# Position table, embedding fetches and recurrence tables moved in a token tower on one core

**Profile.** One profiled execution on the slowest core, in us unless ns is written; L12 is line 12 of the kernel. 1 busy time (PEld: TensorE's weight loads), 2 busy tenths in 40 slices (PEclk: granted clock), 3 DMA queues, 4 the chain that ended last, 5 costly groups with the idle time before them and its releaser, 6 DMA issues. The chain is left out here.

```text
span 3087.6 us, 60607 instructions
## 1 busy us (share of the span) xinstructions
PE 2925.8 (95%) x19562; PEld 2255.0 (73%) x19562; DVE 2225.2 (72%) x7474; ACT 2115.3 (69%) x6298; POOL 1704.7 (55%) x2809
## 2 busy tenths in 40 slices
PE   5899999999999999999999999999999599999999
PEld 3676776777777777777777777776677277777778
DVE  4777777788878888878787888888886355555554
ACT  3666666777777777777777777776676366666664
POOL 5677777666766666666766666666666211101010
PEclk9999999999999999999999999999999699999999
DMA  2000000000000000000000000000000100000000
GB/s 61 8 7 8 8 7 7 5 1 22 1 2 1 1 1 2 22 2 1 2 1 2 1 1 1 1 1 2 1 1 1 28 4 8 8 8 8 8 8 11
DMA packets 23130, 21.16 MB, mean 7 GB/s; under 512 B 3754, under 2 KB 19746, under 8 KB 22818
## 3 DMA queue, kind: packets, MB, share of 16 engines
q1 hardware_dynamic: 20770, 13.10, 1.5%
q0 software_dynamic: 2048, 4.20, 0.9%
HBM read 13.09 MB, written 4.19 MB: 6 GB/s over the span
## 5 line engine op out<-in xcount | busy, mean ns | idle before, releaser
L443 POOL TENSOR_SCALAR lay_probs<-lay_probs,lay_inverse 128x256 f32<-128x256 f32 (+1 forms) x2048 | 889.4, 455 | 681.9 <-DVE lay_inverse L708 666.2
L896 ACT ACTIVATE lay_probs<-lay_probs,lay_least 128x256 f32<-128x256 f32 (+1 forms) x2048 | 903.4, 442 | 466.2 <-DVE lay_least L699 466.1
L699 DVE CUSTOM_DVE_ANT_0 lay_probs<-lay_ps_unit,lay_mask 128x256 f32<-128x256 f32 (+1 forms) x2048 | 589.9, 353 | 58.3 <-PE lay_ps_unit L506 56.6
L713 DVE COPY lay_probsT<-lay_ps_unit 128x512 f32<-128x512 f32 x512 | 351.4, 687 | 182.3 <-PE lay_ps_unit L531 179.9
L506 PEld LDWEIGHTS lay_ps_unit<-lay_K,lay_Q 64*128 64x128 f32 x4096 | 334.6, 187 | 129.7 <-issue 91.8
L506 PE MATMUL lay_ps_unit<-lay_K,lay_Q 64*128 64x256 f32 (+1 forms) x4096 | 409.3, 338 | 12.1 <-DVE lay_probsT L713 12.1
L896 ACT ACTIVATION_READ_ACCUMULATOR lay_probs<-lay_probs,lay_least 128x1 f32 x2048 | 382.6, 187 | 0.0
L433 POOL TENSOR_TENSOR lay_hidden_lo<-lay_hidden,lay_hidden_hi 128x512 fp32r<-128x512 f32 x256 | 324.3, 1287 | 22.3 <-ACT lay_hidden_hi L889 22.3
L409 POOL TENSOR_TENSOR lay_O_lo<-lay_O,lay_O_hi 128x512 fp32r<-128x512 f32 x256 | 330.2, 1290 | 0.7 <-ACT lay_O_hi L918 0.7
L550 PE MATMUL lay_ps_head<-lay_probsT,lay_V 128*64 128x256 f32 x2048 | 324.9, 396 | 0.9 <-DVE lay_probsT L713 0.9
L1375 PEld LDWEIGHTS fus_ps_y<-all_expert_w,fus_hidden 128*128 128x128 f32 x2048 | 266.5, 191 | 20.5
(11 more groups left out here) (279 smaller groups left out, 6437.3 us busy)
## 6 DMA issues: line engine op xcount, KB each, us to landing
out<-fus_total SPq DMA_DIRECT2D x16, 256.0 KB, 2.3
first_raw<-in_L_tok_W SPq DMA_DIRECT2D x8, 256.0 KB, 4.8
first_raw_q<-in_L_tok_Wq SPq DMA_DIRECT2D x4, 256.0 KB, 2.7
first_raw_k<-in_L_tok_Wk SPq DMA_DIRECT2D x4, 256.0 KB, 3.0
first_raw_v<-in_L_tok_Wv SPq DMA_DIRECT2D x4, 256.0 KB, 3.8
first_raw_o<-in_L_tok_Wo SPq DMA_DIRECT2D x4, 256.0 KB, 4.6
all_expert_w<-in_L_ffn_w SPq DMA_DIRECT2D x1, 1024.0 KB, 5.3
all_expert_w<-in_L_ffn_w SPq DMA_DIRECT2D x8, 128.0 KB, 4.7
```

What stands on the lines that cost most here:

```text
L443: gp.tensor_scalar(probs[k % 2][:, a:b], probs[k % 2][:, a:b], inverse[k % 2][:, q:q + 1], 1.0, ALU.mult, ALU.mult)\
L699: dve.tensor_tensor_reduce(out=probs[k % 2][:, a:b], in0=unit_ps[k % 2][h][:, own:own + width], in1=mask[:, 2 * P - width:2 * P], scale=SC ...
L713: dve.tensor_copy(probsT[k % 2][:, 0:4 * P], unit_ps[k % 2][0][:, :]).then_inc(turned_out[0], 1)
L896: act.activation(own, own, ACT.Exp, bias=least[k % 2][:, q:q + 1], scale=-1.0, accum_out=sums[k % 2][:, q:q + 1]).then_inc(exped, 1)
```

**Old kernel.**

| what | us |
|---|---|
| median of 3 runs (lowest, highest) | 3085.84 (3085.26, 3086.33) |
| profiled execution, its time and its span | 3089.49, 3087.6 |
| TensorE busy (share of the span) | 2925.8 (95%) |
| VectorE, ScalarE, GpSimd busy | 2225.2, 2115.3, 1704.7 |
| layers stage, start to last result | 25.04 to 2399.5 |
| VectorE, one 128x128 addition out of a PSUM bank (line 155) | 0.29 |
| GpSimd, two 128x128 position additions (line 424) | 0.86 to 0.88 |

**Computes.**

```python
h = emb[x] + pos[:s][None]                       # x: 32 x 256 tokens, 128 wide
for each of 4 layers:                            # 8 heads of 64, causal softmax
    h = h + attention(h) @ wo + bo
    h = h + relu(h @ w1 + b1) @ w2 + b2
r = layernorm(h)
u = layernorm(r) * ln_w + ln_b
xg, v = split(u @ W_in.T)
Be = (conv(v, 5 taps) + conv_b) @ (B * exp(gamma_log)).T
Lam = exp(-exp(nu_log)) * exp(1j * exp(theta_log))
state[t] = Lam * state[t-1] + Be[t]
h = h + (gelu(xg) * (state @ C.T).real) @ W_out.T + b_out + r
h = h + experts(layernorm(h))                    # top 2 of 8, hidden 256
```

**Patch.** Positions stay as a transposed table `posT` that outlives the embedding stage. GpSimd no longer adds them; VectorE does, when it moves the transposed rows from the bank into `hT` in place of ScalarE's copy. GpSimd's fetches go from slots 1 and 2 to slots 0 and 1. The four exponentials of the recurrence's constants are made in the embedding stage. The doubling batches (`tables_on_vector`) and their two sines go out of the layers stage; in the fused stage an angle for all 256 places at once, two sines 256 wide and products of them give the tables, `make_tables` after slot 3. The first variance matmul (`step(0, 1)`) stands ahead of the tap folding, which takes another bank for its last part.

```diff
+        @block.scalar
+        def _(act):
+            tables.exponents_on_scalar(act)
...
-            def add_position(g, t):
-                gp.wait_ge(gathered[t], (g + (1 - embedded)) * DMA)
-                gp.tensor_tensor(rows[t][:, :], rows[t][:, :], pos_rows[:, t % 2, :], ALU.add).then_inc(rows_ready, 1)
...
-                    if gathers and j >= 2:
-                        for t in (2 * j - 4, 2 * j - 3):
-                            add_position(g + 3, t)
-                    if gathers and 1 <= j < 3:
-                        for t in (2 * j - 2, 2 * j - 1):
+                    if gathers and j < 2:
+                        for t in (2 * j, 2 * j + 1):
                             gp.wait_ge(turned, (g * UNITS + t) * 2 + 1)
                             gather(g + 3, t)
...
-                    pe.wait_ge(rows_ready, g * 4 + (k + 1))
+                    pe.wait_ge(gathered[k], g * DMA + DMA)
...
-            def take_turned(g, k):
+            def take_turned(g, k, embed=False):
                 unit = g * UNITS + k
                 dve.wait_ge(turned, unit * 2 + 2)
+                if embed:
+                    dve.wait_ge(turned_out[1], unit + 1)
+                    half = k % 2 * P
+                    dve.tensor_tensor(columns(hT, g * PAIR + (2 * PAIR + k * P), P), unit_ps[k % 2][1][:, SEQ:SEQ + P],
+                                      posT[:, half:half + P], ALU.add)
...
-                    if g >= TABLES:
-                        tables.tables_on_vector(dve, (g - TABLES) * JS + j - 1)
...
-                if embed:
-                    act.activation(columns(hT, g * PAIR + (2 * PAIR + k * P), P), unit_ps[k % 2][1][:, SEQ:SEQ + P], ACT.Copy)
...
-                    if g == TABLES and j == 0:
-                        tables.exponents_on_scalar(act)
-                    if g == TABLES and j == 3:
-                        tables.sines_on_scalar(act)
...
+                        gp.wait_ge(cos_made, p + 1)
...
+            pe.wait_ge(loaded, weights.loads * DMA)
+            pe.transpose(hidden_ps[0][:, 0:P], w_in[:, :], ident[:, :])
+            pe.transpose(hidden_ps[1][0:N, 0:P], w_out[:, :], ident[:, :])
+            pe.transpose(y_ps[0][:, 0:N], C_rows[0][:, :], ident[0:N, 0:N])
+            pe.transpose(y_ps[0][:, N:2 * N], C_rows[1][:, :], ident[0:N, 0:N]).then_inc(folded, 1)
+            pe.wait_ge(scaled, 1)
+            pe.transpose(y_ps[1][0:N, 0:P], B[:, :], ident[:, :])
+            pe.wait_ge(made, 3)
+            pe.matmul(start_ps[:, 0:E], ones[:, :], weights.gate_row[:, :], start=True, stop=True).then_inc(folded, 1)
+            step(0, 1)
+            pe.wait_ge(prepared, 1)
+            for k in range(TAPS):
...
-                if s == 1:
+                if s == 2:
+                    act.wait_ge(angles, 1)
+                    act.activation(half_sin[:, :], angle[:, :], ACT.Sin, scale=0.5).then_inc(sined, 1)
+                    act.activation(quarter_sin[:, :], angle[:, :], ACT.Sin, scale=0.25).then_inc(sined, 1)
...
+            dve.wait_ge(weights.exped, 4)
+            dve.tensor_scalar(B[:, :], B[:, :], weights.gamma[:, 0:1], None, ALU.mult).then_inc(scaled, 1)
+            chained(dve.tensor_copy(theta_hi[:, :], theta[:, :]))
+            chained(dve.tensor_tensor(theta_lo[:, :], theta[:, :], theta_hi[:, :].bitcast(F32), ALU.subtract))
...
             dve.wait_ge(folded, 2)
+            dve.tensor_copy(BT[:, :], y_ps[1][0:N, 0:P]).then_inc(prepared, 1)
             for t in range(T):
                 dve.tensor_copy(gate_bias[:, t * E:(t + 1) * E], start_ps[:, 0:E])
+
+            dve.wait_ge(placed, 1)
+            chained(dve.tensor_copy(place[:, :], turns_i[:, :]))
+            chained(dve.tensor_scalar(angle[:, :], place[:, :], theta_hi[:, 0:1].bitcast(F32), None, ALU.mult))
+            chained(dve.tensor_scalar(turns[:, :], angle[:, :], 1.0 / (TWO_PI_HI + TWO_PI_LO), None, ALU.mult))
+            chained(dve.tensor_copy(turns_i[:, :], turns[:, :]))
+            chained(dve.tensor_copy(turns[:, :], turns_i[:, :]))
+            for part in (TWO_PI_HI, TWO_PI_LO):
+                chained(dve.scalar_tensor_tensor(out=angle[:, :], in0=turns[:, :], scalar=-part, in1=angle[:, :],
+                                                 op0=ALU.mult, op1=ALU.add))
+            dve.scalar_tensor_tensor(out=angle[:, :], in0=place[:, :], scalar=theta_lo[:, 0:1], in1=angle[:, :],
+                                     op0=ALU.mult, op1=ALU.add).then_inc(angles, 1)
...
+            def make_tables():
+                chained(dve.memset(decay[:, :, :], 1.0))
+                chained(dve.tensor_scalar(decay[:, :, :], decay[:, :, :], weights.nu[:, 0:1], None, ALU.mult))
+                chained(dve.memset(decay[:, :, 0:1], 0.0))
+                dve.wait_ge(sined, 2)
+                chained(dve.tensor_tensor(spare[:, :], quarter_sin[:, :], quarter_sin[:, :], ALU.mult))
+                chained(dve.tensor_scalar(spare[:, :], spare[:, :], -2.0, 1.0, ALU.mult, ALU.add))
+                chained(dve.scalar_tensor_tensor(out=sin[:, 0, :], in0=half_sin[:, :], scalar=2.0, in1=spare[:, :],
+                                                 op0=ALU.mult, op1=ALU.mult))
+                chained(dve.tensor_tensor(spare[:, :], half_sin[:, :], half_sin[:, :], ALU.mult))
+                chained(dve.tensor_scalar(cos[:, 0, :], spare[:, :], -2.0, 1.0, ALU.mult, ALU.add))
+                chained(dve.tensor_copy(cos[:, 1, :], cos[:, 0, :]))
+                chained(dve.tensor_copy(sin[:, 1, :], sin[:, 0, :]))
...
+                if s == 3:
+                    make_tables()
```

More of the change, by code:

```diff
@@ L68, in columns, with embed_stage @@
     return tensor[:, bass.ds(start, count)]
-def embed_stage(nc, hT, ident, ids, emb, pos, index, pos_rows, pairs, beside, tables):
+def embed_stage(nc, hT, ident, ids, emb, pos, index, posT, pairs, beside, tables):
     vocab = emb.shape[0]
@@ L85, in embed_stage @@
         rows = [pool.sbuf(f"rows{t}", [P, P]) for t in range(RING)]
-        posT = pool.sbuf("posT", [P, SEQ])
+        pos_rows = pool.sbuf("pos_rows", [P, 2, P])
         turned = [pool.bank(f"turned{t}") for t in range(RING)]
@@ L213, in load_first, with layers_stage @@
         self.load(sp, 0)
-def layers_stage(nc, hT, ident, weights, emb, index, pos_rows, embedded, tables):
+def layers_stage(nc, hT, ident, weights, emb, index, posT, embedded):
     L, _, HK = weights.dram[0].shape
@@ L322, in layers_stage @@
         gathered = [pool.sem(f"gathered{t}") for t in range(4)]
-        rows_ready = pool.sem("rows_ready")
         zeroed = pool.sem("zeroed")
@@ L377, in wait_projection @@
                 wait_copied(eng, piece_base(g - 1), pieces_by_place(not known(g, 1), True).index(kind))
-        TABLES = TOTAL - 10
         def stream(pair):
@@ L420, in gather @@
                   .then_inc(gathered[t], DMA)
-            def add_position(g, t):
-                gp.wait_ge(gathered[t], (g + (1 - embedded)) * DMA)
-                gp.tensor_tensor(rows[t][:, :], rows[t][:, :], pos_rows[:, t % 2, :], ALU.add).then_inc(rows_ready, 1)
             for t in range(4):
                 gather(embedded, t)
-            for t in range(4):
-                add_position(embedded, t)
             def hidden_lo_of(g, n):
@@ L843, in pair @@
                         change_1(layer, last_read=(piece_base(g - 1), pieces_by_place(True, True).index(("f", 3))))
-                    take_turned(g, 2 * j)
+                    take_turned(g, 2 * j, embed and j < 2)
                     at = take(GROUPS[j][1], at)
@@ L853, in pair @@
                         change_2(layer)
-                    take_turned(g, 2 * j + 1)
+                    take_turned(g, 2 * j + 1, embed and j < 2)
                     at = take(GROUPS[j][3], at)
@@ L897, in exponentials, with take_turned @@
                                    accum_out=sums[k % 2][:, q:q + 1]).then_inc(exped, 1)
-            def take_turned(g, k, embed=False):
+            def take_turned(g, k):
                 unit = g * UNITS + k
                 act.wait_ge(turned, unit * 2 + 1)
-                if embed:
-                    act.activation(columns(hT, g * PAIR + (2 * PAIR + k * P), P), unit_ps[k % 2][1][:, SEQ:SEQ + P], ACT.Copy)
                 act.activation(probsT[k % 2][:, 4 * P:6 * P], unit_ps[k % 2][1][:, 0:2 * P], ACT.Copy)\
@@ L951, in pair @@
                     if j == 2 and embed:
-                        act.wait_ge(turned_out[1], g * UNITS + 4)
+                        act.wait_ge(turned_out[0], g * UNITS + 4)
                     if j == 2 and has_next:
@@ L955, in pair @@
                     at = take(GROUPS[j][0], at)
-                    take_turned(g, 2 * j, embed and j < 2)
+                    take_turned(g, 2 * j)
                     at = take(GROUPS[j][1], at)
@@ L962, in pair @@
                         at = take(GROUPS[j][2], at)
-                        take_turned(g, 2 * j + 1, embed and j < 2)
+                        take_turned(g, 2 * j + 1)
```

(81 more changed lines are left out.)

**Forecast.** The prediction took TensorE as the limit of the undisturbed layers stage. Fetches 33, tables 18 and last stage 3 us made 54 us off 3085.84, so 3032 us, 8 times in 10 between 3010 and 3053.

**Effect.** The edit saved 2.7% of the run time.

| | before | after |
|---|---|---|
| median, us (lowest, highest) | 3086.07 (3085.26, 3086.33) | 3002.48 (2999.67, 3005.27) |
| ratio, 95% interval | 1 | 0.9729 (0.9713 to 0.9744) |
| profiled span, us | 3087.6 | 3003.5 |
| TensorE busy, us (share) | 2925.8 (95%) | 2900.8 (97%) |

The time fell by 83.6 us. The forecast was 54 us and its range ended at 3010.

A forecast was written before the change was run, and what follows sets the result against it.

The forecast's parts named there:

- the crowded slot 2: Layers, fetching pairs: two fetches plus hidden differences and position additions in GpSimd's slot 2; about 4 us lost per pair.
- the discount on the fetch term: Layers, 13 fetching pairs: of 55 us lost, three fifths regained, 33 us, as VectorE gains additions and a wait.
- the term of 3 us: Last stage: first variance runs beside the folding, less table work before the first normalisation; 3 us regained.
- the table operations: Layers, pairs 54 to 59: chained small operations leave VectorE's stream; TensorE idles about 3 us per window, 18 us regained.
- The feared new wait of GpSimd: Slots 0 and 1: GpSimd stalls for TensorE's turn, VectorE's additions delay copies; 39 us cost, about 3104 us; slower 0.03.

**Why the prediction was wrong in its size.**

**The main cause.** The largest part of the 83.6 us, 39.4 us, comes from the slot in which GpSimd issues its indirect fetches of embedding rows. A step takes one pair of sequences through one layer, in four slots; 13 steps of the first layer have fetches. A fetch holds GpSimd for about 2 us (one in the kernel before from 270.48 to 272.50 us). In slot 2, in which GpSimd also makes two differences of hidden tiles, two fetches pushed back the scaling of the next slot's probabilities, and TensorE waited for that scaling, 0.8 to 3.1 us per pair in the kernel before. With the fetches alone put back into slots 1 and 2 the new kernel took 3041.9 us instead of 3002.5, and TensorE's wait was back: 2.2 us per pair, 3.6 in the first. The prediction named the crowded slot 2 as the cause, and that holds.

**The step that failed: the discount on the fetch term.** The prediction worked out that 55 us were lost in the 13 fetching pairs, and then took only three fifths of it as regained, 33 us, because VectorE gains four additions per pair and a wait on ScalarE. Measured are 56.1 us: all of it. In the mean the pairs among the fetches took 40.2 us before (36.6 to 45.0) and take 35.6 after; a pair without fetches takes 34.83. What the discount stood for can be read too: with the additions back on GpSimd and the copies on ScalarE, the pairs in which nothing was held took 35.24 us against 35.53, so by this estimate VectorE's additions and their wait cost 0.3 us per pair, some 4 us in 13 pairs and not 22. The discount had no row behind it. The 55 us had, TensorE's instruction counts, and these caught more than its idle time would have. Between VectorE's last updates of `hT` in steps 0 and 12, 477.6 us apart before and 426.4 us after, TensorE ran the same 3021 matmuls, idle for 35.6 us before and 1.8 us after, and busy for 442.0 and 424.6. So 17.4 of the 51.2 us gained there are matmuls that the trace shows as longer. Part of that is the granted clock, 0.97 in the mean before and 1.00 after: behind a wait of 3.04 us it had fallen to its lower level (0.50 of full, 1.2 GHz, from 155.5 to 158.5 us). By an estimate from these figures, 0.03 of 477.6 us, the clock took some 14 us.

**A second mechanism was missed.** Of the 56 us, 16.0 came from taking the position additions off GpSimd, given the old place of the fetches. The prediction named these additions only as work that GpSimd loses. The traces show something else. VectorE's subtraction `h_lo`, which makes the low part of `hT` from two operands in SBUF, takes 0.75 us at the median. With the additions on GpSimd some of them lasted 3.5 us beside an unbroken run of GpSimd: six in the kernel before, four with the additions alone put back, none in the kernel after or with the fetches alone put back. With the additions alone put back the median was 3012.08 us, 9.6 us more (runs from 3001.74 to 3022.99), while pairs without a held subtraction ran at 35.24 us. The Trainium skill, "SBUF — State Buffer", section "Who interferes with whom", says that a VectorE instruction with two SBUF inputs contends with a GpSimd instruction that reads SBUF. The trace agrees where GpSimd's instruction is a two-operand subtraction: every `h_lo` that was still running when one started lasted 3.5 us. Beside GpSimd's scaling, which reads SBUF too, it does not: in the fetching pairs, subtractions that met the scaling alone lasted 0.68 to 0.80 us.

**The tables were mis-sized: 18 us predicted, 24.7 measured.** The chained operations that build the recurrence's tables were priced by TensorE's idle time, about 3 us in a window of 37. Read from the pace they cost 24.7 us: pairs of up to 39.3 us against 34.84. In that stretch TensorE ran the same 1737 matmuls in both kernels at a granted clock of 1.00; it was idle 16.4 us before and not at all after, and its busy time was 252.3 us before and 244.1 after. So 8.3 us of the delay lie inside what the trace shows as busy. With the batches alone put back at the end of the slot the time was 3025.0 us, 22.5 more. With the same batches in the middle of the slot, where VectorE waited for ScalarE anyway, it was 3011.6, only 9.1 more. So it is more the place in the order than VectorE's total of work that made them dear.

**The last stage gave 1.0 us in the two profiled runs, not 3.** The first variance did leave the queue behind the folding, and the saving was there for a while. Rows of the timeline of the kernel before, from the stage's first VectorE instruction to the output product:

```profile
2402.64 0.24 DVE L1701 TENSOR_SCALAR fus_centre<-all_ident 128x128 f32<-128x128 f32 x1 [3.14 <-PEq L278]
...
2428.75 0.69 DVE L1612 TENSOR_TENSOR fus_drive_c<-fus_Bv,recw_cos 128x512 f32<-128x512 f32 x1 [6.36 <-ACT fus_Bv L1531]
...
2439.88 1.10 PE L1429 MATMUL fus_ps_odd<-fus_product,fus_w_outT 128*128 128x512 f32 x2 [0.87 <-DVE fus_product L1658]
```

The same of the kernel after:

```profile
2319.58 0.40 DVE L1632 TENSOR_SCALAR fus_centre<-all_ident 128x128 f32<-128x128 f32 x1 [3.13 <-PEq L282]
...
2323.31 2.05 PE L1333 MATMUL fus_ps_even<-fus_squared,fus_mean 128*128 128x512 f32 x2
...
2341.84 0.69 DVE L1543 TENSOR_TENSOR fus_drive_c<-fus_Bv,recw_cos 128x512 f32<-128x512 f32 x1 [2.18 <-ACT fus_Bv L1459]
...
2353.04 2.04 PE L1359 MATMUL fus_ps_odd<-fus_product,fus_w_outT 128*128 128x512 f32 x2 [0.86 <-DVE fus_product L1589]
```

The variance, which had run at 2411.78 us, 9.1 us into the stage, runs 3.7 us into it. `drive_c` comes 22.3 us into the stage instead of 26.1, so 3.8 us were won, even with the angles computed in front. But the output product then ran at 2.04 us instead of 1.10. While it ran the granted clock was 1.00 of full before, its upper level of 2.4 GHz, and 0.50 after, its lower level of 1.2 GHz; TensorE had been about as busy around it in both, 11.1 of 20 us before (2422 to 2442 us) and 11.0 after (2339 to 2359 us). The stage as a whole, from the last update of the layers to the end of the span, went from 688.85 to 687.80 us. Four more kernels ran the same code for this stage: it took 684.25 us with the fetches put back, 685.32 with the additions put back, and 685.55 and 687.79 with the old batches in the middle and at the end of the slot. The two slowest of these five are those in which the second variance, too, ran at 2.04 to 2.05 us instead of 1.10, and the fastest is the only one whose output product ran at 1.10. The middle one is 3.3 us below the stage of the kernel before, of which there is one trace. So the term of 3 us is right as far as the order of work goes; in the profiled run the granted clock took back most of it.

**What held.** The direction held, and so did the two causes that were named in the layers, the crowded slot 2 and the table operations. The feared new wait of GpSimd for TensorE's transposes of the unit just normalised did not come: from 90 to 560 us of the trace after, GpSimd waited for VectorE's reciprocals and for its own index copies alone.

**What to carry to other kernels.**

Read what a disturbance costs from the pace of something that comes once per step, with and without it, and not from idle time alone; then do not discount it without a row that speaks for the discount. Before giving small work to an engine that is only three quarters busy, look for the place in its order where it waits anyway: the same batches cost 22.5 us at the end of the slot and 9.1 us in its middle. An engine's slot has room only if its whole list of work, fetch issues included, fits into the slot's time: with the fetches put back, GpSimd's list for slot 2 (3.2 us of scaling, 1.3 and 2.5 of differences, 3.9 of fetches) came to 11 us, and a quarter of a pair of 35.53 us is 8.9.

**What the runs showed of the hardware.**

In the kernel before, a two-operand subtraction of VectorE in SBUF was not slowed in proportion but held, 3.5 us instead of 0.75, across several GpSimd instructions in a row: from 263.53 us to 267.03, over the end of a scaling, an O difference and a hidden difference. VectorE's subtraction had started first, 0.44 us before the O difference, and ended 0.56 us after GpSimd's run of work. Where it started 0.88 to 0.89 us before the O difference it was over in time, in 0.68 us. So 0.45 us of shift between two engines decided over 2.8 us. In the kernel after another such subtraction, `c_lo`, starts 0.12 us after an O difference once per fetching pair and takes 1.70 us against a median of 0.83, until 0.55 us after the end of that difference. This may be why its pairs of 35.53 us are not as short as the 35.24 us seen with the additions on GpSimd; that was not tried.

The same code of the last stage took 687.80 us in one run and 684.25 us in another, with the stage's start at another instant. The columns of the rows below are the stretch, its length, the busy time and number of instructions of TensorE, its weight loads, VectorE, ScalarE and GpSimd, then the granted clock, the DMA share and GB/s. They are matching stretches, about 40 to 80 us into the stage, of the kernel after and then of the one with the fetches put back:

```profile
2359.00:2379.00 20.00, 9.10 (x21) 3.57 (x20) 8.30 (x10) 13.49 (x17) 4.64 (x3) 0.76 0.00 0
2379.00:2399.00 20.00, 17.00 (x80) 11.54 (x81) 10.52 (x33) 9.96 (x16) 2.00 (x2) 0.85 0.00 1
```

```profile
2399.00:2419.00 20.00, 9.73 (x22) 4.08 (x23) 11.19 (x16) 11.14 (x15) 6.27 (x3) 0.76 0.00 0
2419.00:2439.00 20.00, 18.78 (x99) 13.81 (x98) 8.28 (x29) 11.83 (x18) 1.29 (x1) 0.92 0.00 1
```

The granted clock of the last stretch was 0.85 in one and 0.92 in the other. Differences of a few us in such a sparse stage should not be put down to a change of code without a look at that column.
